# Causal attention: maxima dealt to the score steps by cost instead of four per step

## The chip, the core and the metric

The kernel runs on one core of a Trainium2 chip. A core has TensorE (PE: matmuls, results in PSUM), VectorE (DVE), ScalarE (ACT), GpSimd (POOL) and SyncE (SP), which here only issues transfers. Each has its own instruction stream, in order, and they wait for one another by semaphores. The metric is the device time of one execution in microseconds (us). Before the change it is 1529.54 us, the median of three runs (1526.26 to 1533.05).

## What is computed

The input is two sequences of 2048 tokens of width 256. They are normalised; one branch is causal attention with 16 heads of width 16 and rotary positions, the other a mixture of eight experts; the output is `x + s * g`. Cut to the part that the change touches:

```python
q = apply_rope(split(xn @ Wq.T + bq)); k = apply_rope(split(xn @ Wk.T + bk)); v = split(xn @ Wv.T + bv)
att = jnp.einsum('bhqd,bhkd->bhqk', q, k) / sqrt(16)
att = jnp.where(tril, att, -jnp.inf)
att = softmax(att, axis=-1)
y = jnp.einsum('bhqk,bhkd->bhqd', att, v)
s = y.reshape(b, t, d) @ Wo.T + bo
```

## The kernel before

There are four stages, one after the other: normalising, routing and projecting; the experts; the attention (`attend`); and the output projection (`finish`). The change lies in `attend`.

Attention works on 8 groups: two batches times four sets of four heads. In a group the queries are cut into four chunks j of 512 columns. Chunk j meets 4(j+1) blocks of 128 keys, so a group has 40 score steps, 320 in all. The softmax needs the maximum of each query's row before the exponential, and it is found in a pass of its own, ahead of the scores. In that pass queries stand on the partitions: one piece is 128 queries against up to 512 keys, 40 pieces per group, each for four heads (HG). A unit is one head of a piece: one matmul on PE into one of three PSUM banks p_m (MB), and one reduction on DVE: `tensor_reduce` (L1392) for blocks wholly below the diagonal, `tensor_tensor_reduce` with a mask (L1389) for the others, 128 to 512 columns wide. PE may make unit u only when DVE has read unit u-3 (`max_read`).

When a chunk's pieces are done, DVE folds and negates the maxima (neg_top, L1396), PE turns them by a transpose (L1462), DVE splits them into two parts (top_part, L1405 and L1406), and SP writes them by eight small transfers into two extra rows of the queries qs (`tops_in`, L1195). The score matmul then subtracts them itself, since the keys hold ones in these rows. PE waits for them at the first step of each chunk (`top_stored`).

A score step on PE is two pairs. A pair is a maximum, two score matmuls (p_s, L1443) that wait for ACT's exponential of the step before, and another maximum. Then follow the four values matmuls of the step two before (p_y, L1476). Units and scores of opposite halves of the array stand next to each other. In a step on the diagonal, scores and values are 512, 384, 256 or 128 columns wide, in this order; these with less than 512 are called narrow here. ACT takes two exponentials per step (L1355) and, three steps after a chunk's end, copies y (L1343). POOL masks the diagonal block (L1307, `cut`), and between these it mixes the experts' results, by step number, in the first 160 steps (groups 0 to 3). Values of diagonal steps wait for the mask (`p_cut`).

The order is fixed: in step gs four units of piece gs+22 (LAG) are made, one piece for one step, whatever their widths, and the transpose of a finished chunk stands behind the values. A group's first 22 pieces are made ahead of everything; the last 22 steps of the last group have none.

SP has one queue for all of this. It issues for each group, in blocks with waits between them, the twelve loads of the next group's heads, its values, y of each chunk (L1202), the maxima (L1195), and, in groups 4 and 7, loads of the softmax sums and stores of their inverse (L1036), which DVE makes (L1412).

## Time and profile before

| | |
|---|---|
| median of three runs | 1529.54 us |
| profiled execution, device time | 1535.05 us |
| its span | 1533.3 us |
| busy in the span | PE 89%, DVE 70%, ACT 52%, POOL 38% |
| attention's own prologue (552 to 605 us) | PE 46.8 of 53 us, DVE 51.5, TensorE clock 0.50 |
| attention steps (605 to 1454 us) | PE 808 of 849 us, DVE 676, ACT 556, POOL 375, clock 0.90 |
| last stage (1454 to 1533 us) | PE 43 of 79 us, DMA share 0.65, clock 0.76 |

Busy time of PE comprises matmuls that overlap one another, so a PE that is nearly always busy isn't at its peak. The clock is the share of 2.4 GHz granted to TensorE over the stretch; in single microseconds it is 1.00 or 0.50, and at the start of the steps it is 0.50 until 628 us. Exponentials of one step follow each other closely, so the start of one step's first exponential to that of the next is the step's period.

### The profile page before, as it was taken

To read this page: it belongs to the slowest core of one execution; us is meant where nothing else is said; L and a number is where in the kernel's file an instruction comes from. 1 tells how busy PE (TensorE), PEld (TensorE's weight loads), DVE (VectorE), ACT (ScalarE), POOL (GpSimd) and SP (SyncE) were. 2 spreads that over 40 slices of the span, in tenths; PEclk is the share of its full clock that TensorE was granted. 3 is DMA by queue.
4 is the path that set the end of the run, shared out by engine and by line. 5 is a ranking of instruction groups with operands and counts; after the bars stand their busy time and mean duration, and the time that the engine had idled before them with its cause. 6 is when DMAs were issued, how large, how long until landed. Compare 5 with 4: busy or idle time off the path is not lost. (4 is left out here: it accounts for less than half of the span.)

```text
span 1533.3 us, 23124 instructions
## 1 busy us (share of the span) xinstructions
PE 1361.9 (89%) x7826; PEld 784.4 (51%) x7826; DVE 1069.1 (70%) x2475; ACT 790.6 (52%) x1038; POOL 577.8 (38%) x611
## 2 busy tenths in 40 slices
PE   1868985999999969999999999899999999999855
PEld 1547774888888845434434343334434434443244
DVE  7478886444444359888887889787788888787043
ACT  1224553444444401675775676565665766667810
POOL 3734443222111021788787787771001010010123
PEclk9979997999999965898997999897887998799977
DMA  9689997343235222714615518327017026000166
GB/s 289 250 292 326 338 349 255 105 130 123 96 96 85 52 78 42 128 55 77 129 54 100 109 53 124 78 51 112 17 18 110 16 35 97 9 9 18 55 204 209
DMA packets 121745, 182.95 MB, mean 119 GB/s; under 512 B 12913, under 2 KB 78258, under 8 KB 118322
## 3 DMA queue, kind: packets, MB, share of 16 engines
q1 hardware_dynamic: 112434, 156.58, 39.4%
q0 software_dynamic: 9216, 25.18, 5.7%
q8 instruction: 50, 0.82, 0.2%
q14 instruction: 45, 0.37, 0.1%
HBM read 101.24 MB, written 75.76 MB: 115 GB/s over the span
## 5 line engine op out<-in xcount | busy, mean ns | idle before, releaser
L1355 ACT ACTIVATE probs<-p_s 128x1024 f32<-128x1024 f32 (+3 forms) x640 | 541.5, 895 | 340.1 <-PE p_s L1443 339.1
L1434 PE MATMUL p_m<-ks,qs 48*128 48x512 f32 (+3 forms) x1280 | 500.2, 475 | 44.7 <-DVE tops L1392 15.4
L1392 DVE TENSOR_REDUCE tops<-p_m 128x1 f32<-128x512 f32 x768 | 476.3, 683 | 87.2 <-PE p_m L1434 86.1
L1434 PEld LDWEIGHTS p_m<-ks,qs 48*128 48x128 f32 x1280 | 244.0, 208 | 401.3 <-DVE tops L1392 221.9
L1443 PE MATMUL p_s<-qs,ks 50*128 50x512 f32 (+3 forms) x1280 | 393.5, 436 | 3.2 <-ACT probs L1355 3.1
L1476 PE MATMUL p_y<-probs,vs 128*32 128x512 f32 (+3 forms) x2560 | 328.0, 588 | 5.3 <-POOL probs L1307 5.1
L1307 POOL TENSOR_SCALAR_AFFINE_SELECT probs<-probs 128x512 f32<-128x512 f32 x128 | 81.5, 637 | 488.5 <-ACT probs L1355 487.1
L1389 DVE CUSTOM_DVE_ANT_0 sifted<-p_m,after_row 128x384 f32<-128x384 f32 (+3 forms) x512 | 223.7, 486 | 28.9 <-PE p_m L1434 25.0
L1443 PEld LDWEIGHTS p_s<-qs,ks 50*128 50x128 f32 x1280 | 206.7, 203 | 31.9 <-ACT probs L1355 27.7
L944 DVE TENSOR_TENSOR hid_e<-p_eu,gelu_e 128x512 f32<-128x512 f32 x64 | 44.3, 692 | 119.5 <-ACT gelu_e L900 119.5
L511 POOL DMA_INDIRECT xb<-store,send x64 | 67.5, 1055 | 89.7 <-ACT q_high L541 64.8
L1476 PEld LDWEIGHTS p_y<-probs,vs 128*32 128x32 f32 x2560 | 52.5, 112 | 81.8 <-issue 64.1
L900 ACT ACTIVATE gelu_e<-p_eg 128x512 f32<-128x512 f32 x64 | 38.3, 598 | 97.1 <-PE p_eu L87 97.0
L87 PE MATMUL p_d<-w_h,hid_eh 128*128 128x256 f32 x256 | 72.6, 284 | 0.0
L1274 POOL DMA_INDIRECT got<-ob,fetch x64 | 65.8, 1029 | 17.2 <-issue 11.8
L87 PE MATMUL p_d<-w_h,hid_el 128*128 128x256 f32 x256 | 71.5, 279 | 0.0
L87 PE MATMUL p_d<-w_l,hid_eh 128*128 128x256 f32 x256 | 71.5, 279 | 0.0
L871 POOL TENSOR_TENSOR w_l<-w_first,w_h 128x2048 fp32r<-128x2048 f32 (+1 forms) x8 | 29.2, 3666 | 94.6 <-ACT w_h L916 82.9
L871 POOL TENSOR_TENSOR w_l<-w,w_h 128x2048 fp32r<-128x2048 f32 (+1 forms) x8 | 29.8, 3752 | 90.5 <-ACT w_h L916 83.1
L1290 POOL TENSOR_SCALAR part<-got,cw 128x256 f32<-128x256 f32 x64 | 58.7, 935 | 0.0
L948 DVE TENSOR_TENSOR hid_el<-hid_e,hid_eh 128x512 fp32r<-128x512 f32 x64 | 57.9, 904 | 0.7
L87 PE MATMUL p_eg<-xt_h,w_h 128*128 128x512 f32 x128 | 51.1, 399 | 0.0
(208 smaller groups left out, 1931.7 us busy)
## 6 DMA issues: line engine op xcount, KB each, us to landing
xb<-zeros SPq DMA_DIRECT2D x8, 1024.0 KB, 6.1
qkh<-q_high SPq DMA_DIRECT2D x32, 256.0 KB, 2.4
qkl<-q_low SPq DMA_DIRECT2D x32, 256.0 KB, 3.1
v<-v_out SPq DMA_DIRECT2D x8, 1024.0 KB, 6.5
rows<-xb SPq DMA_DIRECT2D x8, 1024.0 KB, 7.4
ob<-e_out SPq DMA_DIRECT2D x8, 1024.0 KB, 5.6
qs<-qkh SPq DMA_DIRECT2D x32, 256.0 KB, 7.8
ks<-qkh SPq DMA_DIRECT2D x32, 256.0 KB, 12.3
```

The source lines that it names most:

```text
L87: mm = pe.matmul(out, weights[a], moving[b], start=first and n == 0, stop=last and n == 2)
L511: nc.gpsimd.indirect_dma_start(a["xb"], bass.IndirectOffsetOnAxis(ap=send[:, k, t:t + 1], axis=0), xr_all[:, t, :], None).then_inc(sent, 16)
L871: nc.gpsimd.tensor_tensor(w_l[u][:, cols], w[u][:, cols], w_h[u][:, cols].bitcast(F32), ALU.subtract).then_inc(w_low, 1)
L1274: nc.gpsimd.indirect_dma_start(got[k][t % 2][:], None, a["ob"], bass.IndirectOffsetOnAxis(ap=keep["fetch"][:, k, t:t + 1], axis=0)).then_i ...
L1290: st.mark(g.tensor_scalar(part[k][:], got[k][t % 2][:], cw[:, 2 + k, t:t + 1], None, ALU.mult))
L1307: g.affine_select(own, own, [[0, HG], [1, P]], ALU.is_ge, zero, 0, -1).then_inc(p_cut, 1)
L1355: s_.activation(probs[gs % DEEP][:, 2 * r:2 * r + 2, 0:w], p_s[r][:, :, 0:w], ACT.Exp).then_inc(p_ready, 1)
L1389: v.tensor_tensor_reduce(sifted[unit % SIFT][:, 0:w], p_m[unit % MB][:, 0:w], after_row[:, CH - w:CH], 1.0, LOW, ALU.add, ALU.max, top).th ...
L1392: v.tensor_reduce(top, p_m[unit % MB][:, 0:w], AX.X, ALU.max).then_inc(max_read, 1)
L1434: t_.matmul(out[:, 0:w], qs[u][rows, p, t * P:(t + 1) * P], ks[u][rows, p, c * CH:c * CH + w]).then_inc(max_made, 1)
L1443: return t_.matmul(out[:, 0:CH - skip], ks[g % 2][rows, p, k * P:(k + 1) * P], qs[g % 2][rows, p, j * CH + skip:(j + 1) * CH])
L1476: mm = t_.matmul(p_y[h * R:(h + 1) * R, skip:CH], vs[g % 2][:, k, h * R:(h + 1) * R], probs[gs % DEEP][:, h, 0:CH - skip], start=(k == 0), ...
```

## The change

The steps and the pieces of all groups are now lists over chunks q of the whole program (0 to 31). In the last group the chunks come in falling order, 3, 2, 1, 0. All units, the transposes among them (h equal to HG), form one list UNITS. Each has a cost, 128 columns more than its width; each step has a weight, 128 more than the width of its scores. A step takes as many units as keep the units' cost ahead of the steps' weight by a lead of 0.53 group, which in the last group melts to 0.1. `need` forces the units up to a chunk's transpose to be made at least five steps before the chunk's first step. There are still 1280 maxima and 32 transposes; 91 units instead of 90 are made before the first step.

In the new order a step has 0 to 9 units. In a group such as the second, full steps have mostly four 512-wide units or five or six of which some are narrower, and narrow steps three, three and two (384, 256, 128 columns), with one more or a transpose here and there. In the last group a step has mostly two or three, two steps have six (step 291) and nine (step 303), and the last unit, a transpose, stands in step 311.

SP issues step by step: one load of the next group's heads per step for twelve steps, then the values; maxima in the step in which their transpose is made; y four steps after its chunk's end; sums at the ninth and inverse at the 31st step of groups 4 and 7. DVE makes the second reciprocal after all its units.

The core of the diff:

```diff
-        LAG = 22
-        STEPS = [(j, i) for j in range(CPB) for i in range(TC * (j + 1))]
-        MAXES = [(j, TC * j + r, c) for j in range(CPB) for r in range(TC) for c in range(j + 1)]
+        CHUNKS = [(g, j) for g in range(len(GROUPS)) for j in (range(CPB) if g + 1 < len(GROUPS) else reversed(range(CPB)))]
+        STEPS = [(q, k) for q, (g, j) in enumerate(CHUNKS) for k in range(TC * (j + 1))]
+        PIECES_M = [(q, TC * j + r, c) for q, (g, j) in enumerate(CHUNKS) for r in range(TC) for c in range(j + 1)]
...
+        SPLIT = False
+        EARLY = 5
+        LEAD, LAST_LEAD = 0.53, 0.1
...
+        for n in range(ALL + 1):
+            if n < ALL:
+                UNITS += [(n, h) for h in range(HG)]
+            if n - 1 in END:
+                TURN[PIECES_M[n - 1][0]] = len(UNITS)
+                UNITS.append((n - 1, HG))
+        cost = [P + maximum_width(n) if h < HG else CH for n, h in UNITS]
+        per_group = sum(cost) / len(GROUPS)
+        weight = [P + CH - score_skip(gs) for gs in range(ALL)]
+        need = [max((TURN[q] + 1 for q in range(len(CHUNKS)) if FIRST[q] <= gs + EARLY), default=0) for gs in range(ALL)]
...
+            return LEAD - max(passed - len(GROUPS) + 1, 0.0) * (LEAD - LAST_LEAD)
...
+            while done < len(UNITS) and (spent + cost[done] / 2 < (passed + lead(passed)) * per_group or done < need[max(gs, 0)]):
+                spent += cost[done]
+                done += 1
+            until.append(done)
...
@@ sync
+            for gs in range(ALL):
+                g, s = divmod(gs, S)
+                if g + 1 < len(GROUPS) and s < PIECES:
+                    if gs:
+
+                        sp.wait_ge(s_made, 2 * gs)
+                    heads(g + 1, s, s + 1)
...
+                for q in range(len(CHUNKS)):
+                    if TURN[q] in units_of(gs):
+                        tops_in(q)
+                if gs >= 4 and gs - 4 in END:
+                    y_out(END.index(gs - 4))
...
+                    if gs == (NG * (b + 1) - b) * S + 30:
                         sp.wait_ge(inv_ready, b + 1)
                         for hg in range(NG - b):
                             inv_out(sp, a, inverse[b][hg * HG * C:(hg + 1) * HG * C], hg, b, C, inv_stored[b])
...
@@ vector
-                for b in range(B):
-                    if n == (NG * S + LAG + ENDS[2] - 2, ALL)[b]:
-                        dve.wait_ge(sums_loaded[b], 16 * (H - HG * b))
-                        v.reciprocal(inverse[b][:], sums[b][:]).then_inc(inv_ready, 1)
+            dve.wait_ge(sums_loaded[1], 16 * (H - HG))
+            v.reciprocal(inverse[1][:], sums[1][:]).then_inc(inv_ready, 1)
...
@@ tensor
-            def pair(gs, n, r):
+            def pair(gs, r, units):
 
-                if n < ALL:
-                    maximum(n, 2 * r)
+                if units:
+                    unit(units[0])
                 if gs:
                     pe.wait_ge(p_ready, 2 * (gs - 1) + r + 1)
-                score(gs, 2 * r + 1)
-                score(gs, 2 * r).then_inc(s_made, 1)
-                if n < ALL:
-                    maximum(n, 2 * r + 1)
+                first = 1 - UNITS[units[0]][1] % 2 if units else 1
+                score(gs, 2 * r + first)
+                score(gs, 2 * r + 1 - first).then_inc(s_made, 1)
+                for u in units[1:]:
+                    unit(u)
```

The program of PE at the end of the second group, before: the last two of its narrow steps (scores 256 and 128 wide). p_m are maxima, p_s scores, p_y values.

```order
L1434 MATMUL p_m<-ks,qs 128x384
L1443 MATMUL p_s<-qs,ks 128x256 x2
L1434 MATMUL p_m<-ks,qs 128x384 x2
L1443 MATMUL p_s<-qs,ks 128x256 x2
L1434 MATMUL p_m<-ks,qs 128x384
L1476 MATMUL p_y<-probs,vs 32x512 x4
L1434 MATMUL p_m<-ks,qs 128x512
L1443 MATMUL p_s<-qs,ks 128x128 x2
L1434 MATMUL p_m<-ks,qs 128x512 x2
L1443 MATMUL p_s<-qs,ks 128x128 x2
L1434 MATMUL p_m<-ks,qs 128x512
L1476 MATMUL p_y<-probs,vs 32x384 x4
```

And after, at the same place:

```order
L1452 MATMUL p_m<-ks,qs 128x512
L1497 MATMUL p_y<-probs,vs 32x512 x4
L1452 MATMUL p_m<-ks,qs 128x512
L1465 MATMUL p_s<-qs,ks 128x256 x2
L1452 MATMUL p_m<-ks,qs 128x512
L1465 MATMUL p_s<-qs,ks 128x256 x2
L1497 MATMUL p_y<-probs,vs 32x512 x4
L1452 MATMUL p_m<-ks,qs 128x512
L1465 MATMUL p_s<-qs,ks 128x128 x2
L1452 MATMUL p_m<-ks,qs 128x512
L1465 MATMUL p_s<-qs,ks 128x128 x2
L1497 MATMUL p_y<-probs,vs 32x384 x4
```

Four maxima stood in each of these steps; now two stand in each, and the narrower ones are made elsewhere.

PE in the last group, before: the last maxima, steps of scores and values alone, and the last transpose (p_m<-ident_f,neg_top).

```order
L1434 MATMUL p_m<-ks,qs 128x512
L1476 MATMUL p_y<-probs,vs 32x512 x4
L1443 MATMUL p_s<-qs,ks 128x512 x4
L1476 MATMUL p_y<-probs,vs 32x512 x4
L1462 MATMUL p_m<-ident_f,neg_top 128x128
```

After, the step with nine units (step 303) and the steps behind it:

```order
L1452 MATMUL p_m<-ks,qs 128x512
L1465 MATMUL p_s<-qs,ks 128x512 x2
L1452 MATMUL p_m<-ks,qs 128x512 x3
L1452 MATMUL p_m<-ks,qs 128x128 x2
L1465 MATMUL p_s<-qs,ks 128x512 x2
L1452 MATMUL p_m<-ks,qs 128x128 x2
L1456 MATMUL p_m<-ident_f,neg_top 128x128
L1497 MATMUL p_y<-probs,vs 32x512 x4
L1465 MATMUL p_s<-qs,ks 128x512 x4
L1497 MATMUL p_y<-probs,vs 32x512 x4
L1465 MATMUL p_s<-qs,ks 128x384 x4
L1497 MATMUL p_y<-probs,vs 32x512 x4
```

Maxima now go on far into the last group, and the transpose stands directly behind the ninth unit, followed by steps with few or none.

SP at the end of the stage, before: y<-, maxima (qs<-top_part) and inverse.

```order
L1202 DMA yt<-y 128x512 [waits y_ready]
L1195 DMA qs<-top_part 1x4x128 [waits max_read]
L1195 DMA qs<-top_part 1x4x128 x7
L1202 DMA yt<-y 128x512 [waits y_ready]
L1036 DMA inv<-inverse 8x256 [waits inv_ready]
L1036 DMA inv<-inverse 8x256 x11
L1046 DMA y_first<-yt 128x1x512 [waits inv_stored0]
L1047 DMA inv_first<-inv 128x1x512
L1046 DMA y_first<-yt 128x1x512
L1047 DMA inv_first<-inv 128x1x512
L1254 DMA wo<-in_woT 128x2x256
```

After, in the same stretch:

```order
L1234 DMA yt<-y 128x512 [waits y_ready]
L1226 DMA qs<-top_part 1x4x128 [waits max_read]
L1226 DMA qs<-top_part 1x4x128 x7
L1036 DMA inv<-inverse 8x256 [waits inv_ready]
L1036 DMA inv<-inverse 8x256 x11
L1226 DMA qs<-top_part 1x4x128 [waits max_read]
L1226 DMA qs<-top_part 1x4x128 x7
L1234 DMA yt<-y 128x512 [waits y_ready] x2
L1046 DMA y_first<-yt 128x1x512 [waits inv_stored0]
L1047 DMA inv_first<-inv 128x1x512
```

The twelve stores of inverse, which wait for DVE's reciprocal, have moved ahead of the last eight transfers of maxima.

## Rows read from the trace of the kernel before

**Rows 1.** Windows cut at groups; columns: us, busy (count) of each engine, clock, DMA, GB/s.
```profile
711.00:817.00 106.00, 101.99 (x646) 42.76 (x646) 89.90 (x237) 69.49 (x84) 84.57 (x105) 0.92 0.46 92
1254.00:1365.00 111.00, 107.31 (x642) 46.01 (x642) 89.61 (x236) 69.58 (x84) 10.15 (x16) 0.85 0.29 46
1365.00:1451.00 86.00, 80.72 (x550) 29.27 (x552) 44.84 (x100) 68.30 (x84) 9.46 (x15) 1.00 0.11 33
```

**Rows 2.** Timeline, a full step: start, length, engine, line, work, idle before.
```profile
1298.90 2.48 DVE L1392 TENSOR_REDUCE tops<-p_m 128x1 f32<-128x512 f32 x4 [0.21 <-PE p_m L1434]
1300.07 1.07 PE L1476 MATMUL p_y<-probs,vs 128*32 128x512 f32 x8
1301.60 0.69 DVE L1389 CUSTOM_DVE_ANT_0 sifted<-p_m,after_row 128x512 f32<-128x512 f32 x1 [0.21 <-PE p_m L1434]
```

**Rows 3.** Timeline of ACT: last steps of the seventh group.
```profile
1352.87 1.94 ACT L1355 ACTIVATE probs<-p_s 128x1024 f32<-128x1024 f32 x2 [0.65 <-PE p_s L1443]
1355.21 1.94 ACT L1355 ACTIVATE probs<-p_s 128x1024 f32<-128x1024 f32 x2 [0.40 <-PE p_s L1443]
1357.85 1.51 ACT L1355 ACTIVATE probs<-p_s 128x768 f32<-128x768 f32 x2 [0.70 <-PE p_s L1443]
1360.44 1.09 ACT L1355 ACTIVATE probs<-p_s 128x512 f32<-128x512 f32 x2 [1.08 <-PE p_s L1443]
1362.90 0.67 ACT L1355 ACTIVATE probs<-p_s 128x256 f32<-128x256 f32 x2 [1.37 <-PE p_s L1443]
1365.56 1.94 ACT L1355 ACTIVATE probs<-p_s 128x1024 f32<-128x1024 f32 x2 [2.00 <-PE p_s L1443]
```

**Rows 4.** Windows at half clock, four of the eight in the stage.
```profile
717.70:734.20 16.50, 16.50 (x78) 7.38 (x79) 10.33 (x25) 7.01 (x9) 15.31 (x19) 0.50 0.67 112
959.20:969.40 10.20, 6.13 (x30) 2.99 (x31) 3.04 (x5) 2.59 (x4) 7.58 (x9) 0.52 0.68 174
1099.20:1120.00 20.80, 20.80 (x98) 10.01 (x99) 12.30 (x37) 10.65 (x14) 0.63 (x1) 0.51 0.07 20
1260.00:1277.00 17.00, 17.00 (x80) 7.71 (x80) 10.97 (x26) 7.13 (x10) 1.27 (x2) 0.50 0.57 81
```

**Rows 5.** Timeline of ACT: third to ninth step, groups 1 and 3.
```profile
715.94 0.60 ACT L1355 ACTIVATE probs<-p_s 128x512 f32<-128x512 f32 x1
737.13 1.94 ACT L1355 ACTIVATE probs<-p_s 128x1024 f32<-128x1024 f32 x2 [0.58 <-PE p_s L1443]
...
929.28 0.60 ACT L1355 ACTIVATE probs<-p_s 128x512 f32<-128x512 f32 x1
944.89 1.94 ACT L1355 ACTIVATE probs<-p_s 128x1024 f32<-128x1024 f32 x2 [0.76 <-PE p_s L1443]
```

**Rows 6.** Timeline of ACT: first steps of the last group without maxima.
```profile
1410.52 3.86 ACT L1355 ACTIVATE probs<-p_s 128x1024 f32<-128x1024 f32 x4 [0.53 <-PE p_s L1443]
1414.54 3.37 ACT L1355 ACTIVATE probs<-p_s 128x1024 f32<-128x1024 f32 x4 [0.17 <-PE p_s L1443]
1418.39 1.08 ACT L1355 ACTIVATE probs<-p_s 128x512 f32<-128x512 f32 x2 [0.48 <-PE p_s L1443]
1419.76 0.66 ACT L1355 ACTIVATE probs<-p_s 128x256 f32<-128x256 f32 x2 [0.28 <-PE p_s L1443]
1421.16 3.77 ACT L1355 ACTIVATE probs<-p_s 128x1024 f32<-128x1024 f32 x4 [0.75 <-PE p_s L1443]
```

**Rows 7.** Timeline: last transfers of maxima, reciprocal, stores of inverse.
```profile
1412.46 1.73 DVE L1412 RECIPROCAL inverse<-sums 96x256 f32<-96x256 f32 x1
1412.56 4.90 SPq L1195 DMA_DIRECT2D qs<-top_part  x8
1425.84 4.04 SPq L1036 DMA_DIRECT2D inv<-inverse  x12
```

**Rows 8.** DMA issues of the page: KB each, us from issue to landing.
```profile
yt<-y SPq DMA_DIRECT2D x32, 256.0 KB, 2.0
```

**Rows 9.** Timeline: PE's weight load behind a late mask.
```profile
963.27 0.20 PEld L1476 LDWEIGHTS p_y<-probs,vs 128*32 128x32 f32 x8 [5.38 <-POOL probs L1307]
```

More of the change, by code:

```diff
@@ new lines, in pair, with values @@
+                score(gs, 2 * r + first)
+                score(gs, 2 * r + 1 - first).then_inc(s_made, 1)
+                for u in units[1:]:
+                    unit(u)
+            def values(gs, r):
+                q, k = STEPS[gs]
+                skip = score_skip(gs)
+                whole = skip > 0 or k == 0 or not SPLIT
+                if whole and r == 0:
+                    return
+                if r == 0 or whole:
+                    if diagonal(gs):
+                        pe.wait_ge(p_cut, cuts(gs))
+                    else:
+                        pe.wait_ge(p_ready, 2 * gs + 2)
+                if k == 0 and q:
+                    pe.wait_ge(y_ready, q)
+                first, last = (skip, CH) if whole else (r * CH // 2, (r + 1) * CH // 2)
@@ L1475, in values @@
                 for h in range(HG):
[L1476 to L1478 removed]
+                    mm = t_.matmul(p_y[h * R:(h + 1) * R, first:last], vs[group_of(gs) % 2][:, k, h * R:(h + 1) * R],
+                                   probs[gs % DEEP][:, h, first - skip:last - skip], start=(k == 0), stop=(gs in END))
@@ L1480, in _ @@
+                if r == 1:
+                    mm.then_inc(pv_done, 1)
             pe.wait_ge(c_loaded, 16 * 2)
             pe.wait_ge(rows_set, 2)
-            pe.wait_ge(in_loaded[0], 16 * PIECES)
-            for n in range(LAG):
-                for h in range(HG):
-                    maximum(n, h)
-                if turn_after(n):
-                    turn(n)
+            for u in range(until[0]):
+                unit(u)
             pe.wait_ge(rows_set, 4)
             for gs in range(ALL):
-                n = gs + LAG
-                g, j, k = at_step(gs)
-                if n < ALL and n % S == 0:
-                    pe.wait_ge(in_loaded[n // S % 2], 16 * PIECES * (n // S // 2 + 1))
+                q, k = STEPS[gs]
@@ L1496, in _ @@
                 if k == 0:
-                    pe.wait_ge(top_stored[j], TOPS * (g + 1))
+                    pe.wait_ge(top_stored[q % CPB], TOPS * (q // CPB + 1))
+                units = units_of(gs)
                 for r in range(2):
-                    pair(gs, n, r)
-                if gs % S == 2:
-                    pe.wait_ge(v_loaded[g % 2], 16 * (g // 2 + 1))
-                if gs >= 2:
-                    values(gs - 2)
-                if turn_after(n):
-                    turn(n)
@@ L1507, in _ @@
-            values(ALL - 2)
-            values(ALL - 1)
+                    pair(gs, r, units[:(len(units) + 1) // 2] if r == 0 else units[(len(units) + 1) // 2:])
+                    if gs % S == 2 and r == 0:
+                        pe.wait_ge(v_loaded[group_of(gs) % 2], 16 * (group_of(gs) // 2 + 1))
+                    if gs >= 2:
+                        values(gs - 2, r)
+            for gs in range(ALL - 2, ALL):
+                for r in range(2):
+                    values(gs, r)
```

239 lines of the change are left out of this document (104 added, 135 removed).

## The prediction

> **What bounds the kernel now.** I read the page first, then windows cut at the groups of the attention stage, then its timeline. The stage runs from about 605 to 1454 us of a span of 1533.3 us, and nothing outside it is changed except its own prologue's bookkeeping. In it TensorE (PE) is busy almost throughout, VectorE (DVE) about 85%, ScalarE (ACT) about 65% of a group [rows 1]. The reader should see two limits there. In a step in which both the score blocks and the four maxima are 512 wide, the period is 2.70 us (1298.90 to 1301.60): DVE needs 2.48 us for the four maxima and then waits 0.21 us, since the next maximum stands on PE behind the 1.07 us of values [rows 2]. In a step whose score block is narrow, the maxima are still four, mostly 512 wide: from start to start 2.59, 2.46 and 2.66 us for 384, 256 and 128 columns, ACT then waiting 1.1 to 2.0 us for PE, which waits for DVE. A full step with narrow maxima (256 wide here) takes only 2.34 us [rows 3]. So the work of DVE is dealt badly: too much to narrow steps, too little to some full ones.
>
> The third reading is the clock. It was granted in full except in stretches at half (1.2 instead of 2.4 GHz), of 10 to 21 us each. Four of eight are shown [rows 4]; the others begin near 823, 1038, 1154 and 1318 us and look like the first. Five of the eight (717.7, 824, 1038.6, 1154.6, 1260) begin in the third step of a group, where six of seven steps in a row are narrow; two (1099, 1318) after the narrow steps of the third chunk; one (959.2) when PE stood 5.4 us for a mask on GpSimd (POOL) [rows 9]. In group 1 the clock fell, in group 3 at the same place it did not: the third to eighth steps took 21.2 us (715.94 to 737.13) and 15.6 us (929.28 to 944.89) [rows 5]. That is 5.6 us for one fall. Groups 1 to 6 take 654 us, 109 each (711 to 1365.56); group 1 less its fall is 100.4. So 654 - 6 x 100.4 = 52 us, or 6.5 us for each of eight falls.
>
> **Dealing the maxima by cost.** The same 1280 maxima are made. By the order of the new kernel a group has 28 steps with a full score block, mostly with four 512-wide maxima or five or six narrower ones, and 12 narrow steps with three, three and two (at 384, 256, 128) where four stood. Full steps: 21 at 2.70 us [rows 2] and 7, just behind narrow ones, whose values are narrow too, at DVE's 2.48 us: 56.7 + 17.4 = 74.1. Narrow steps: three maxima are 3 x 0.62 = 1.86 us of DVE, and with the 1.07 us of values and two shortened score pairs I take 2.0; two maxima, 1.24 us, with 0.85 us of values, 1.4. Four chunks: 4 x (2.0 + 2.0 + 1.4) = 21.6. With 0.4 us for each of four transposes, now ahead of the values: 97.3 us against 100.4. I take 2.6 us per group, over seven groups -18 us. The bounds: DVE alone needs about 24 x 2.48 for the undiagonal maxima, 26 for the diagonal, 3 for the turns, 89 us per group, so at best -77 us; at the other end the steps with five or six units, which stand behind three banks, eat the gain and 1 us more per group: +7.
>
> **Masks on POOL.** In the first four groups POOL is busy 84.6 of 106 us, in the later ones 10 [rows 1]. A diagonal step's values wait for its mask, and that stands behind POOL's mixing work, by step number about 2.0 us per step. Four narrow steps need 8.0 + 4 x 0.64 = 10.6 us of POOL and now last 8.1, not 10.2. The two steps by which values lag hide some 3.5 us of it; where six of seven steps are narrow POOL falls some 5 us behind. I take 2 us for each of groups 1 to 3: +6 us (0 to +15).
>
> **Falls of the clock.** The seven falls without a hole come where PE streams least: few columns of scores and values, DVE setting the pace. These steps now last 1.4 to 2.0 instead of 2.5 to 2.7 us with the same values in them, so PE does more per microsecond just there. I expect six of eight falls to go, among them that of 959, since the loads of the next group, issued in bursts before, are now issued one per step, and POOL's late input (a transfer in that burst) should be on time. 6 x 6.5 = -39 us; the bounds are all eight, -52, and 0 or more. TensorE at half clock from before the stage until 628 us stays.
>
> By the Trainium skill, "TensorE: Matmul & The Clock Gate", section "Part 1: The HAM clock gate", activity releases the throttle, and an idle TensorE gets it back. The trace agrees only in part: it recovers while busy, but seven of the eight falls come with PE busy and not idle. If idleness alone counted, dealing would save no fall.
>
> **The last group.** Before, its first 18 steps carry maxima and the last 22 none: the latter go at ACT's pace, 4.02 us for two full steps, 1.37 to 1.40 us for narrow ones [rows 6], the group 85 us in all. Now two or three maxima stand in nearly each step to the 31st: I take 2.2 us for such a full step, between 2.01 (none) and 2.34 (four small ones). 22 at 2.2, four without at 2.0, and two with bursts (six and nine units, where `need` forces them) at 3.5 and 4.3: 64.2. Twelve narrow ones by rows 6: 17.2, and 1.2 for copies of y: 82.6 us, -2.4. The falling order then makes two waits. Chunks 2 and 1 need their maxima in the qs rows four steps after their turn: 1.1 us of DVE, 4.90 us for eight issues and some 2.0 us to land, as y's transfers do [rows 7, 8], 8.0 against 1.0 + 6.7 us of steps: 0.3 us each. The last chunk is worse, as the SP order shows: DVE's reciprocal comes after all units, and SP waits for it before the twelve stores of inverse, and only then issues the last eight transfers of maxima. 1.1 + 1.74 + 4.04 + 4.90 + 2.0 = 13.8 us against 8.7 us of steps: PE stands 5.1 us. Before, the reciprocal ran too, but nothing stood behind it. The stall idles PE, and may add a fall; I take +1. The last group: -2.4 + 0.6 + 5.1 + 1 = +4 us (-3 to +12). The first loads of the final stage are issued later too, just before the end; their cover is the final stage's own issue chain, cost 0 to 3, I take 0.
>
> **Sum.** -18 + 6 - 39 + 4 = -47 us on the profiled execution of 1535.05 us (span 1533.3): 1488. The median of the runs shown, 1529.54, is 5.5 us below it, about one fall; so I predict 1482 us.
>
> **The rivals.** A, the forecast: falls largely go. 50%.
> B: POOL's masks hold PE in groups 0 to 3, holes of 2 to 3 us come with them and the falls there stay (four or five), those of the later groups go. For it: POOL's 80% and the hole at 963 [rows 9]. Against: three quarters of the holes are covered by the lag. 1482 + 3 x 6.5 = 1502. 18%.
> C: the falls keep their number, because they don't hang on the width of the steps: groups 3 and 7 had the same row of steps and no fall, so the relation is loose. Then 1529.5 - 18 + 6 + 4 = 1521, or 1515 without POOL's part. The skill's idle rule named above would give this too. 22%.
> D, slower: the maxima of each group's widest chunk land too late. Turn to use is four steps, now 8.1 instead of 10.2 us, and 1.5 us of the turn's own step; the path is 8.0. It decides once the path is over 9.6 us, by other transfers in the queue. A hole of 2 us with a fall behind it costs 8.5; in all seven groups with the old falls kept that is 1521 + 60 = 1581, and in three 1547. 10%.
>
> **Numbers.** A to C hold nine tenths; B and C reach to 1521, A's good end with all falls gone and POOL free is 1482 - 13 - 6 = 1463, and DVE's bound lies below that. I give 1458 to 1525. About 0.5% (7.6 us) can be told from no change, so faster means below 1521.9: A, B and most of C, 0.83; same: the rest of C, 0.08; slower 0.09.
>
> **What would show it.** Narrow steps of 2.0, 2.0 and 1.4 us from exponential to exponential, ACT's waits in them under 1 us; full steps still at 2.7; groups of 97 us where the clock is full; at most three stretches of half clock between 640 and the end; in the first four groups waits of PE for POOL; in the last group the twelve stores of inverse ahead of the last transfers, and PE standing about 5 us before the last chunk. Wrong it would be if the half-clock stretches stay as many, if PE stands for top_part at each fourth chunk, or if full steps with five or six maxima take well over 3 us.

## The result: slower, because TensorE's clock falls twice as often

The changed kernel takes 1587.32 us (median of four runs, 1583.92 to 1592.65) against 1527.9 us: 1.0387 times the time of the kernel before, 95% interval 1.0343 to 1.0431. The forecast was 1482 us, with a range to 1525. Its profiled execution has a span of 1588.3 us, 55.0 more than before. By the start of the first and last exponentials in both traces they lie here: groups 0 to 6 803.4 us instead of 760.2 (+43.2), the last group 88.1 instead of 85.1 (+3.0), all behind the last exponential's start 92.7 instead of 82.7 (+10.0), what is ahead of the steps -1.3. Executions of one and the same kernel differ here by up to 3.7%, so medians are compared with medians, and a trace stands for one execution.

The page of the kernel after: busy us and share, then the granted clock in 40 slices (9 is full).

```profile
PE 1403.6 (88%) x7826; PEld 801.9 (50%) x7826; DVE 1073.4 (68%) x2475; ACT 797.0 (50%) x1038; POOL 577.0 (36%) x611
PEclk9789996999999855896896887896687999999777
```

Windows cut at groups 1, 2, 4, 6 and 7 (the second, third, fifth, seventh and last; columns as in [rows 1]):

```profile
719.00:835.00 116.00, 109.50 (x646) 47.05 (x644) 90.22 (x236) 70.65 (x84) 84.23 (x105) 0.82 0.38 82
835.00:956.00 121.00, 115.09 (x648) 48.49 (x648) 90.67 (x238) 70.46 (x84) 84.84 (x106) 0.79 0.37 81
1071.00:1196.00 125.00, 121.89 (x644) 51.68 (x642) 91.85 (x237) 70.77 (x84) 11.39 (x19) 0.71 0.26 45
1303.00:1407.00 104.00, 99.86 (x639) 40.85 (x639) 89.95 (x204) 69.93 (x84) 10.19 (x17) 0.95 0.31 52
1407.00:1496.00 89.00, 81.16 (x556) 29.96 (x558) 45.34 (x132) 68.15 (x84) 9.86 (x16) 0.93 0.05 17
```

DVE's busy time in a group is what it was (90 us), the length is not, and it goes with the clock column: 104 us at 0.95, 125 us at 0.71. Counting the microseconds at half clock in the trace from 640 us to the last exponential, the kernel before has eight falls and 140 us, this one 18 falls and 255 us. Three of them, one from each kind of place:

```profile
845.00:872.00 27.00, 27.00 (x124) 11.90 (x124) 16.62 (x39) 13.06 (x16) 17.16 (x22) 0.50 0.68 129
1128.00:1166.00 38.00, 37.70 (x162) 16.26 (x155) 22.66 (x74) 16.22 (x21) 2.54 (x4) 0.51 0.02 8
1210.00:1227.00 17.00, 17.00 (x72) 6.69 (x73) 9.95 (x26) 7.57 (x10) 1.27 (x2) 0.51 0.81 134
```

The clock is at 0.50 or 0.51 with PE busy all but 0.3 us, as in three of the four windows of [rows 4], but for up to 38 us at a time.

Where the clock was full, narrow steps became shorter and others longer. ACT's timeline in group 6, the last three steps (narrow) and then the seventh to ninth (start of one step to start of the next):

```profile
1401.92 1.59 ACT L1377 ACTIVATE probs<-p_s 128x768 f32<-128x768 f32 x2 [0.83 <-PE p_s L1465]
1404.38 1.09 ACT L1377 ACTIVATE probs<-p_s 128x512 f32<-128x512 f32 x2 [0.87 <-PE p_s L1465]
1405.99 0.66 ACT L1377 ACTIVATE probs<-p_s 128x256 f32<-128x256 f32 x2 [0.53 <-PE p_s L1465]
1407.55 3.77 ACT L1377 ACTIVATE probs<-p_s 128x1024 f32<-128x1024 f32 x4 [0.90 <-PE p_s L1465]
...
1316.45 1.97 ACT L1377 ACTIVATE probs<-p_s 128x1024 f32<-128x1024 f32 x2
1319.49 1.02 ACT L1377 ACTIVATE probs<-p_s 128x1024 f32<-128x1024 f32 x1 [1.06 <-PE p_s L1465]
1322.79 1.94 ACT L1377 ACTIVATE probs<-p_s 128x1024 f32<-128x1024 f32 x2 [1.07 <-PE p_s L1465]
```

The narrow steps take 2.46, 1.61 and 1.56 us where they took 2.59, 2.46 and 2.66 [rows 3]. The steps with six units (1316.45) and five (1319.49) take 3.04 and 3.30 us. Of the 28 full steps of a group twelve have five or six units. Three of them stand together, the 19th to 21st; here they are in group 5, at full clock, before and after, each time with the start of the step behind them:

```profile
1198.68 1.94 ACT L1355 ACTIVATE probs<-p_s 128x1024 f32<-128x1024 f32 x2 [0.66 <-PE p_s L1443]
1201.05 1.94 ACT L1355 ACTIVATE probs<-p_s 128x1024 f32<-128x1024 f32 x2 [0.43 <-PE p_s L1443]
1203.52 1.94 ACT L1355 ACTIVATE probs<-p_s 128x1024 f32<-128x1024 f32 x2 [0.53 <-PE p_s L1443]
1205.97 1.51 ACT L1355 ACTIVATE probs<-p_s 128x768 f32<-128x768 f32 x2 [0.52 <-PE p_s L1443]
```

```profile
1246.21 2.19 ACT L1377 ACTIVATE probs<-p_s 128x1024 f32<-128x1024 f32 x2 [0.76 <-PE p_s L1465]
1249.85 1.94 ACT L1377 ACTIVATE probs<-p_s 128x1024 f32<-128x1024 f32 x2 [1.44 <-PE p_s L1465]
1253.11 2.08 ACT L1377 ACTIVATE probs<-p_s 128x1024 f32<-128x1024 f32 x2 [1.32 <-PE p_s L1465]
1256.11 1.51 ACT L1377 ACTIVATE probs<-p_s 128x768 f32<-128x768 f32 x2 [0.93 <-PE p_s L1465]
```

They took 2.37, 2.47 and 2.45 us and now take 3.64, 3.26 and 3.00.

A group at full clock can be put together from the shortest time of each of its 40 steps in groups 1 to 6. Group 6 has to be left out of it from the 19th step on: it makes the last group's maxima there, which come in falling order, so its 19th to 21st steps have four units each instead of six, six and five and take 2.77, 2.53 and 2.64 us. So taken, a group without falls is 100.2 us, and was 99.8. With all of group 6 in it the sum would be 96.2 us and look like a gain. The sum is good to 1 or 2 us: e2_rising below, with the same dealing in these groups, has 101.8. So the dealing gained nothing at full clock that can be seen; what the narrow steps gave, the twelve full ones with five and six units took.

The 43 us are in the clock. In groups 0 to 6 the changed kernel was at half clock for 269 us, with the first 26 us of the stage, the kernel before for 163. Seven groups of 100.2 us leave 102 us of its 803.4, and seven of 99.8 leave 62 of 760.2: in both 0.38 us for each microsecond at half clock. By this estimate, which counts the waits for masks with the clock, 40 of the 43 us are falls and 3 the dealing.

The end of the stage, SP, PE and ACT in order of time:

```profile
1476.10 1.73 DVE L1432 RECIPROCAL inverse<-sums 96x256 f32<-96x256 f32 x1
...
1477.86 4.19 SPq L1036 DMA_DIRECT2D inv<-inverse  x12
...
1482.10 4.90 SPq L1226 DMA_DIRECT2D qs<-top_part  x8
...
1488.08 1.22 PE L1465 MATMUL p_s<-qs,ks 50*128 50x512 f32 x4 [3.96 <-DMA qs<-top_part]
...
1488.98 3.56 ACT L1377 ACTIVATE probs<-p_s 128x1024 f32<-128x1024 f32 x4 [4.99 <-PE p_s L1465]
...
1493.44 0.65 SPq L1046 DMA_DIRECT2D y_first<-yt  x1
...
1498.58 0.33 SPq L1234 DMA_DIRECT2D yt<-y  x1
...
1505.64 1.28 ACT L1609 ACT_TABLE_LOAD   x1 [7.13 <-PEq L1059]
```

The twelve stores of inverse stand ahead of the last maxima, and PE stands until 1488.08 (3.96 us idle for them, ACT 4.99); the clock is at half from 1487 on. Then y's last store, issued at 1498.58, lies behind 1.4 MB of loads for the next stage issued from 1493.44, and the next stage starts 7.06 us after it, where it was 2.49 before (1453.20 to 1455.69). The next stage itself took 82.7 instead of 77.6 us. Its kernel lines are the same, and in the sixteen kernels below it takes 74.4 to 80.6 us, with either end of the attention (76.5 with the end of the change and equal dealing), so these 5 us need not be the change's.

### The profile page after: what moved, and what is told of

It reads as the page before. It is cut to its first block and busy times, and to the rows that moved or that the text cites. A ratio compares the mean times of both kernels' runs of the same rounds, so it can differ in the third digit from the quotient of the medians.

```text
span 1588.3 us, 23125 instructions
## 1 busy us (share of the span) xinstructions
PE 1403.6 (88%) x7826; PEld 801.9 (50%) x7826; DVE 1073.4 (68%) x2475; ACT 797.0 (50%) x1038; POOL 577.0 (36%) x611
## 5 line engine op out<-in xcount | busy, mean ns | idle before, releaser
L1377 ACT ACTIVATE probs<-p_s 128x1024 f32<-128x1024 f32 (+3 forms) x640 | 547.9, 896 | 383.9 <-PE p_s L1465 379.9
L1418 DVE TENSOR_REDUCE tops<-p_m 128x1 f32<-128x512 f32 x768 | 483.1, 683 | 123.8 <-PE p_m L1452 120.3
L1452 PE MATMUL p_m<-ks,qs 48*128 48x512 f32 (+3 forms) x1280 | 515.6, 496 | 40.9 <-DVE tops L1415 13.9
L1452 PEld LDWEIGHTS p_m<-ks,qs 48*128 48x128 f32 x1280 | 253.8, 218 | 444.7 <-DVE tops L1418 258.8
L1465 PE MATMUL p_s<-qs,ks 50*128 50x512 f32 (+3 forms) x1280 | 423.1, 459 | 6.1 <-DMA qs<-top_part 4.0
L1497 PE MATMUL p_y<-probs,vs 128*32 128x512 f32 (+3 forms) x2560 | 352.9, 629 | 11.0 <-POOL probs L1331 10.8
L1465 PEld LDWEIGHTS p_s<-qs,ks 50*128 50x128 f32 x1280 | 216.4, 215 | 30.2 <-ACT probs L1377 16.1
L1497 PEld LDWEIGHTS p_y<-probs,vs 128*32 128x32 f32 x2560 | 54.1, 115 | 91.6 <-issue 56.9
L1298 POOL DMA_INDIRECT got<-ob,fetch x64 | 65.8, 1029 | 17.2 <-issue 11.8
L1599 PE MATMUL p_o<-wo,y_in 128*128 128x256 f32 x96 | 32.8, 518 | 21.0 <-DVE y_in L1620 21.0
```

The costliest lines, as they stand in the source:

```text
L1298: nc.gpsimd.indirect_dma_start(got[k][t % 2][:], None, a["ob"], bass.IndirectOffsetOnAxis(ap=keep["fetch"][:, k, t:t + 1], axis=0)).then_i ...
L1377: s_.activation(probs[gs % DEEP][:, 2 * r:2 * r + 2, 0:w], p_s[r][:, :, 0:w], ACT.Exp).then_inc(p_ready, 1)
L1418: v.tensor_reduce(top, p_m[u % MB][:, 0:w], AX.X, ALU.max).then_inc(max_read, 1)
L1452: t_.matmul(p_m[u % MB][:, 0:w], qs[g % 2][rows, p, t * P:(t + 1) * P], ks[g % 2][rows, p, c * CH:c * CH + w]).then_inc(max_made, 1)
L1465: return t_.matmul(p_s[h // 2][:, h % 2, 0:CH - skip], ks[g % 2][rows, p, k * P:(k + 1) * P], qs[g % 2][rows, p, j * CH + skip:(j + 1) * CH])
L1497: mm = t_.matmul(p_y[h * R:(h + 1) * R, first:last], vs[group_of(gs) % 2][:, k, h * R:(h + 1) * R], probs[gs % DEEP][:, h, first - skip:la ...
```

## Experiments

All are compared with the kernel before on the same chip, where its median was 1521.3 to 1528.9 us, so the ratio and not the median is to be compared between rows. "Clock" is the mean granted clock of a whole execution, lowest and highest of all executions and, in brackets, that of the profiled one. Half clock and falls are counted in the profiled execution, from 640 us to the last exponential; groups 0 to 6 are from the same trace. "Undisturbed" is the sum over 40 steps of the shortest of groups 1 to 6, from the 19th step on of groups 1 to 5; a step disturbed in all of them still counts too much in it.

| | median us | ratio (95%) | clock | falls | half clock us | groups 0-6 | undisturbed |
|---|---|---|---|---|---|---|---|
| before | 1527.9 | 1 | 0.877-0.916 (0.900) | 8 | 140 | 760.2 | 99.8 |
| the change | 1587.3 | 1.039 (1.034-1.043) | 0.853-0.857 (0.853) | 18 | 255 | 803.4 | 100.2 |
| e1_equal | 1532.8 | 1.005 (0.996-1.013) | 0.892-0.917 (0.917) | 8 | 89 | 737.6 | 98.8 |
| e2_rising | 1583.1 | 1.038 (1.032-1.045) | 0.851-0.863 (0.863) | 20 | 256 | 803.8 | 101.8 |
| e3_mixspread | 1596.4 | 1.043 (1.035-1.052) | 0.837-0.851 (0.849) | 19 | 297 | 818.8 | 103.6 |
| e4_twice | 1572.7 | 1.030 (1.023-1.037) | 0.910-0.932 (0.923) | 6 | 58 | 800.2 | 109.7 |
| e5_by_width | 1532.4 | 1.007 (1.002-1.011) | 0.877-0.911 (0.894) | 12 | 130 | 741.4 | 100.4 |
| e6_by_step | 1582.2 | 1.033 (1.025-1.041) | 0.854-0.875 (0.854) | 17 | 255 | 812.6 | 101.0 |
| e7_equal_rising | 1528.2 | 0.997 (0.992-1.001) | 0.886-0.913 (0.900) | 7 | 103 | 741.7 | 99.0 |
| e8_before_twice | 1541.3 | 1.012 (1.007-1.017) | 0.915-0.934 (0.934) | 4 | 29 | 757.3 | 104.4 |
| e9_thin | 1530.6 | two runs | 0.879-0.901 (0.901) | 9 | 112 | 730.8 | 97.1 |
| e10_six | 1690.3 | 1.109 (1.099-1.118) | 0.812-0.822 (0.812) | 14 | 448 | 894.9 | 112.5 |
| e11_width_filled | 1514.1 | 0.989 (0.981-0.997) | 0.900-0.929 (0.914) | 7 | 79 | 741.5 | 100.1 |
| e12_before_filled | 1516.7 | 0.995 (0.991-0.998) | 0.891-0.927 (0.891) | 8 | 173 | 773.4 | 100.4 |
| e13_capped | 1541.8 | 1.008 (1.001-1.014) | 0.876-0.908 (0.878) | 17 | 201 | 777.0 | 99.5 |
| e14_capped_rising | 1528.3 | 1.004 (0.999-1.008) | 0.879-0.914 (0.879) | 14 | 207 | 772.9 | 100.8 |
| e15_capped_mix | 1504.7 | 0.986 (0.976-0.996) | 0.907-0.935 (0.907) | 7 | 80 | 740.6 | 99.7 |
| e16_width_mix | 1509.9 | 0.990 (0.979-1.001) | 0.880-0.915 (0.909) | 9 | 101 | 736.8 | 98.5 |

Where the profiled clock stands at one end of its range, the trace has more or less half clock than the kernel usually has: more in e6, e10, e12, e13, e14 and e15, less in e1, e2, e8 and e9.

**Which part of the change.** e1_equal: four units in every step again.

```diff
-        LEAD, LAST_LEAD = 0.53, 0.1
+        LEAD, LAST_LEAD = 0.55, 0.1
-        cost = [P + maximum_width(n) if h < HG else CH for n, h in UNITS]
+        cost = [1 if h < HG else 0 for n, h in UNITS]
-        weight = [P + CH - score_skip(gs) for gs in range(ALL)]
+        weight = [1 for gs in range(ALL)]
```

> The changed kernel with one part undone: four units in every step again whatever their widths (cost 1 per maximum, weight 1 per step, lead 22 steps). Falling order, melting lead, one load per step and the late inverse stay. Theory A (the dealing by cost puts five or six units, which wait for banks, into steps whose values are thin or late, and these are where the clock falls): the falls go back to about eight, half-clock time between 640 us and the last step from about 250 to about 140 us; groups 0 to 6 take 760 us instead of 803; total about 1587 - 43 = 1544, the rest being the end (3 + 10 us). Theory B (the transfers issued step by step cause the falls): the falls stay at about 18 and the time stays near 1580. Theory C (GpSimd's late masks): falls in groups 0 to 3 alone go, about 1565.

Measured 1533, groups 0 to 6 at 737.6 us: the loss is in the dealing, not in the transfers issued step by step. Its page, of the execution with the highest clock of its four, shows the clock back:

```profile
PEclk9979997999999975799899999997999989999678
```

e2_rising: cost dealing kept, `range(CPB)` in all groups, LAST_LEAD 0.53.

> The changed kernel with the last group's chunks in rising order and the lead kept at 0.53 to the end; the dealing by cost stays. All theories: groups 0 to 6 as in the changed kernel (803 us). The end alone is tested: no wait of 5 us for the last maxima, as the reciprocal and the stores of inverse come many steps earlier; the last group 85 us instead of 88 (with the last 18 steps without maxima at ScalarE's pace). If the 10 us lost behind the last exponential come from y's last store standing behind the loads of the final stage, they stay, since these loads are still issued only after the last step but one: total about 1583. If they come from the stall, they go too: about 1573.

1583, and 80.3 us behind the last exponential instead of 92.7: the stall and the late y store go with the new end (y's last store at 1504.36, next stage at 1506.84). But this trace had a fall of 17 us in its last group (91.6 us), so the whole stays within the other's interval. The 1583 us were foretold for a late store that stays; it doesn't stay, so the number is luck.

e5_by_width and e6_by_step each undo half of the dealing: the former has every weight 1, the latter every maximum's cost 1.

> The changed kernel with half of the dealing: units dealt by their width (cost kept), but every step of equal weight, so narrow steps keep three to six units and the amount of DVE work per step is even. What the equal dealing gave back (groups 0 to 6 from 803 to 738 us, 64 us of it) is split by this run and its sister. Theory A1 (the harm is in bursts of five and six units): bursts stay, in narrow steps too, so most of the loss stays: 1575. Theory A2 (the harm is in taking units away from narrow steps, which leaves PE with little to stream and makes the full steps the longer): it goes: 1535.

> The other half: every unit costs the same, steps weighted by the width of their scores, so a full step gets four or five units and a narrow one four, three and two whatever their widths. Theory A1 (bursts): up to five 512-wide units in a step, nine to ten such steps in a group: as bad or worse than the change, 1585 to 1600. Theory A2 (narrow steps left thin): as bad as the change, 1580. If it is fast (1535), the harm needs the maxima's widths: six narrow maxima bunched in one step.

1532 and 1582: the harm is in weighting the steps by the width of their scores. Dealing by the maxima's own width costs 0.7%, with an interval that begins at 0.2%. This pair doesn't tell A1 (bursts) from A2 (thin narrow steps), as the expectations said it would, since weighting the steps makes both. e5 still has steps of six units, but in groups 0 to 5 none above 17 x 128 columns of maxima; the change has one or two of 20 in each of the first seven groups, e6 several.

e7_equal_rising: `e1` with the end of the kernel before.

> The changed kernel with four units in every step, rising order and a constant lead: what is left of the change is the issue of transfers step by step and the transposes inside the pairs. The equal dealing alone gave 1524 to 1542, with 92 us in the last group and y's last store 4.6 us late behind the loads of the final stage and a wait for the last maxima. If these are the price of falling order and melting lead, this one takes 10 to 15 us less: 1518, at or below the kernel before (1528). If the new transfers cost something by themselves: above 1528.

1528, the kernel before again (0.992 to 1.001). The 10 to 15 us expected from the end did not show in the medians; its trace had 24 us of half clock in the last group.

**Bursts or thin steps.** Both start from e7. e9_thin:

```diff
+        QUOTA = {P: 3, 2 * P: 3, 3 * P: 2}
+        LESS = {u for gs in range(ALL) if score_skip(gs) for u in units_of(gs)[QUOTA[score_skip(gs)]:]}
...
+            return min(w, P) if u in LESS else w
```

> Equal dealing in rising order (1528 us, seven falls, 103 us at half clock), with one thing of the change added: in narrow steps the units beyond three, three and two (384, 256, 128 wide) are made only 128 columns wide, so part of the maxima is left out and the full steps stay at four. Narrow steps get as thin as in the change, without any burst elsewhere. Theory A2 (thin narrow steps alone bring the clock down): falls rise to 14 or more, half-clock time to 200 us or more, groups 0 to 6 stay near 740 us in spite of the missing work. Theory A1 (bursts of five and six units in full steps do it): falls at most seven, groups 0 to 6 shorter by some 5 us each: 705.

e10_six:

```diff
                 UNITS += [(n, h) for h in range(HG)]
+                if n % 4 == 1:
+                    UNITS += [(n, h) for h in (2, 3)]
```

> Equal dealing in rising order, with the other thing added: every fourth step carries six units, two of them a repeat of maxima already made (on TensorE and VectorE both), so narrow steps stay as full as before and bursts of six stand in ten steps of a group. The repeated work itself costs up to 10 x 1.2 us per group, so groups 0 to 6 take 790 to 830 us at any rate, and the clock is what is read. A1: falls rise to 14 or more, half-clock time to 200 us or more. A2: falls and half-clock time as in equal dealing (seven, 103 us) or less.

Thin narrow steps left the clock about as it was in the profiled execution (112 us at half clock against 103), though PE had less to do; its other execution took 1548 us at a clock of 0.879, so this rests on little. Six units in every fourth step brought 448 us at half clock, in 14 falls of up to 65 us. But e10 also makes 20 more maxima in each group on both engines (a group undisturbed takes 112.5 us), so it doesn't tell a burst from VectorE being the limit for longer. Groups 0 to 6 took 731 and 895 us, where 705 or 740 and 790 to 830 had been expected. The slices of e10:

```profile
PEclk9799989999998557965966966965966966966977
```

What a burst does to PE's work is seen at the seventh step of group 5 in the traces of the change and of e1, on PE's timeline (start, length, what ran, idle before it and what ended it). First the changed kernel, whose clock fell at 1210:

```profile
1208.03 0.43 PE L1497 MATMUL p_y<-probs,vs 128*32 128x128 f32 x8
...
1208.39 0.32 PE L1452 MATMUL p_m<-ks,qs 48*128 48x128 f32 x1
...
1208.80 0.32 PE L1452 MATMUL p_m<-ks,qs 48*128 48x128 f32 x1
...
1209.39 0.53 PE L1452 MATMUL p_m<-ks,qs 48*128 48x128 f32 x2 [0.27 <-DVE tops L1418]
...
1209.94 0.74 PE L1452 MATMUL p_m<-ks,qs 48*128 48x512 f32 x2
...
1210.61 1.94 PE L1497 MATMUL p_y<-probs,vs 128*32 128x512 f32 x8
```

And with equal dealing, where it did not:

```profile
1149.59 0.43 PE L1497 MATMUL p_y<-probs,vs 128*32 128x128 f32 x8
...
1149.94 0.50 PE L1452 MATMUL p_m<-ks,qs 48*128 48x512 f32 x1
...
1150.37 0.54 PE L1452 MATMUL p_m<-ks,qs 48*128 48x512 f32 x2
...
1151.29 0.44 PE L1452 MATMUL p_m<-ks,qs 48*128 48x512 f32 x1
...
1151.65 1.06 PE L1497 MATMUL p_y<-probs,vs 128*32 128x512 f32 x8
```

From the thin 128-wide values to the next full ones it is 2.06 us with equal dealing (1149.59 to 1151.65) and 2.58 us in the changed kernel (1208.03 to 1210.61). Six units stand before them instead of four, and wait for a bank (0.27 us idle before the pair), while they are 1536 columns wide together instead of 2048: PE has less to stream in a longer time. That this is what brought the clock down here is argued from the one place; the runs with maxima made twice, below, test the general form of it. Five 512-wide units in a step, as in the eighth, keep DVE for 3.1 us.

e13_capped: the changed kernel with no step above the cost of four wide maxima, forced ones aside; e14_capped_rising is the same in rising order.

```diff
-            while done < len(UNITS) and (spent + cost[done] / 2 < (passed + lead(passed)) * per_group or done < need[max(gs, 0)]):
+            while done < len(UNITS) and (spent + cost[done] / 2 < (passed + lead(passed)) * per_group
+                                         and (gs < 0 or spent + cost[done] - begun <= HG * (P + CH)) or done < need[max(gs, 0)]):
```

> The changed kernel with one limit: outside the forced units no step takes more cost than four 512-wide maxima have (4 x 640). Steps with five 512-wide maxima are gone (3.3 us each where the clock was full), what they carried goes to the narrow steps behind; steps with six or seven units, most of them 128 to 384 wide, remain. If the loss is in steps whose VectorE work is over that of four wide maxima: half-clock time from about 250 to 120 us, groups 0 to 6 from 803 to about 735 us, 1525 to 1540 in all. If the number of units is what counts: falls at the seventh, 19th, 20th and 25th steps stay, 1570 to 1580.

> The same limit in rising order with the lead kept to the end, for a version that beats both: last group 85 to 90 us, no stall, y's last store in time. By the first case above 1505 to 1515, by the second 1570.

1542 and 1528: the limit alone gives back some 46 of the 59 us lost. In groups 0 to 5 of e13 eight steps still have five to seven units, but none is above 16 x 128 columns, so the size of a step's VectorE work counts for more than the number of units. The trace of e13, one of its executions with the lowest clock, doesn't reach what was expected (201 us at half clock and 777 in groups 0 to 6, against 120 and 735), and e14 missed its 1505 to 1515. In the trace of e13 groups 4 to 6 take 104, 102 and 109 us, groups 1 to 3, with the mixing, 114, 124 and 113.

**POOL's masks.** e3_mixspread: `MIX_STEPS = 9`.

> The changed kernel with GpSimd's mixing of the experts' results spread over nine steps per tile instead of five (steps 0 to 287 instead of 0 to 159). Theory C (the falls at the fourth step of groups 1, 2 and 3 follow a mask that comes 1.5 us late): these three falls go, PE's waits for the mask drop from 28 us to below 8, groups 1 to 3 become like group 6 (104 to 108 us instead of 115 to 121), together -20 to -30 us: 1560. Theory A alone: waits go, but the falls at steps 13 and 23 to 26 of groups 0 to 3 stay and others take the place of those at step 3; -5 to -10 us: 1580.

It failed as a test. PE's loads waited for masks as long as before (17.6 us against 17.2), as the mixing now stood before masks in all groups; the falls left the fourth step of groups 1 to 3 but came elsewhere (at steps 1, 19 and 27). e15_capped_mix takes the mixing out of the narrow steps instead:

```diff
-                t, turn = divmod(gs, MIX_STEPS)
-                if t < NT:
+                t, turn = divmod(sum(score_skip(s) == 0 for s in range(gs)), MIX_STEPS)
+                if t < NT and score_skip(gs) == 0:
```

> The capped dealing in rising order with GpSimd's mixing done only in steps with a full score block, so that it stands before no mask of a narrow step. In the capped run the first groups still had falls at the fourth step (groups 1 to 3: 114 to 124 us) where a mask came up to 1.7 us late, while groups 4 to 6, in which GpSimd does not mix, took 102 to 109. If the late masks bring these falls: TensorE's waits for the mask (19 us) nearly go, groups 1 to 3 become 102 to 109, 30 us less in all: about 1500. If not: waits go, falls stay, 1520 to 1530.

1505 against e14's 1528 (0.986 and 1.004 times the kernel before), the intervals apart. The traces have 80 and 207 us at half clock, though that of e14 is its lowest in clock; over all executions but the lowest of each, the clock is 0.916 to 0.935 against 0.897 to 0.914. e15 has no fall at the fourth step of groups 1 to 3, e14 had two. Waits of PE's loads for masks (us in total, times, longest), in the change, in e14 and in e15:

```profile
PEld p_y L1497 <- POOL probs L1331: 17.2, 25, 1.7
```

```profile
PEld p_y L1499 <- POOL probs L1333: 13.8, 28, 1.7
```

```profile
PEld p_y L1499 <- POOL probs L1333: 8.8, 19, 1.7
```

From e14 to e15 the waits went down by a third and didn't vanish. So where GpSimd's mixing stands is a second cause, shown with the bursts capped; that it acts by the late masks fits, and is not shown apart, since the edit also spreads the mixing over more steps.

**Work for PE that nobody needs.** e4_twice makes maxima twice in the change, in narrow steps, the two behind them and all of five or more units; e8_before_twice does so in the narrow steps of the kernel before. The core of e4:

```diff
+                    if twice:
+                        t_.matmul(p_m[u % MB][:, 0:w], qs[g % 2][rows, p, t * P:(t + 1) * P],
+                                  ks[g % 2][rows, p, c * CH:c * CH + w])
```

> The changed kernel in which PE makes each maximum twice over (the same matmul into the same bank, the first result overwritten) in narrow steps, the two steps behind them, and all steps of five and more units: PE is given work just where it waits for DVE. Theory A in its general form (the clock falls where PE streams too little between two values; it isn't the number of units by itself): the half-clock time shrinks from about 250 to under 120 us, and the time falls by up to 40 us in spite of 0.2 us more per doubled maximum where PE is the limit: 1550. If the falls come from something else than PE's activity (power, transfers, chance): the falls stay, and the time rises to 1590 to 1610.

> The kernel before, with each maximum made twice over (same matmul, same bank) in narrow steps alone, where PE waits for DVE: work for PE that nobody needs. If the clock falls where PE streams too little, the five falls at the third step of a group and the two at the 24th go: half-clock time from 140 to below 40 us, and the time falls by 30 to 45 us: 1490. If PE's activity in these steps doesn't set the clock: falls as before, time 1528 to 1540.

The clock answered as foretold: 255 to 58 us and 140 to 29 us at half clock, and over all executions a clock of 0.910 to 0.932 against 0.857 at most in the change, and of 0.915 to 0.934 against 0.913 at most in the kernel before on the same chip. The time did not (1550 and 1490 expected, 1573 and 1541 measured): the repeats took as much or more (an undisturbed group 100.2 to 109.7 and 99.8 to 104.4 us). That the clock follows what PE does is shown by it, and that maxima alone, without values, are enough for it; that it can be bought this way is not. In fewer steps:

> A version meant to beat both kernels: units dealt by their width with steps of equal weight (94.5 us for a group without falls, the least so far), rising order and constant lead as before the change (last group 85 us, no stall, y's last store in time), and maxima made twice over in the steps 2, 3, 4, 6 and 7 of each group, where the clock fell. If the filling works as in the earlier run (140 to 29 us of half clock) the falls at the start of the groups go and cost is 1 to 2 us per group: groups 0 to 6 at 690 to 700 us and 1480 in all. If falls only move to the next thin stretch: 1515 to 1530.

> The kernel before with maxima made twice over only in the second to fourth step of each group (12 units), just where five of its eight falls began. Cost by the earlier run about 0.3 us for each such step, 7 us in all; the falls at the third step should go (5 x 5.6 us) and those at the 14th and 24th stay: 1528 - 28 + 7 = 1507. If the fall only comes a few steps later instead: 1530 to 1540.

1514 and 1517, 1.1 and 0.5% below the kernel before, where 1480 and 1507 were expected. The 94.5 us that e11 started from was taken over all of groups 1 to 6; without the later steps of group 6 it is 100.4. And e16_width_mix, the same dealing as e11 without repeats and with the mixing of e15, is as fast:

> Units dealt by width, steps of equal weight, rising order, constant lead, nothing made twice, mixing in full steps only. The same dealing in falling order took 741 us for groups 0 to 6 and had 97 us in the last group; rising order should give 85 to 90 there and y's last store in time. Masks were hardly waited for in it, so the mixing should change little: 1515 in all, the gain being that of the end. If making maxima twice was what brought the earlier filled version to 1514, this one is at 1525 to 1530.

1510: so e11's gain need not be the repeats'. e15, e11 and e12 are the versions whose intervals lie wholly below the kernel before, by 1.4, 1.1 and 0.5%.

## Why the prediction was wrong

- **Falls of the clock** (six of eight go, -39 us): this step failed, and its sign. Instead half clock went from 140 to 255 us, some 40 us more of time by the estimate above, masks included. The prediction looked at the narrow steps alone, where the falls of before began, and took each to be thin because its maxima kept it long. That the dealing lengthens other steps, with no more scores and values in them, stood in the sum only as "bounds"; full steps of well over 3 us were named as a sign of being wrong, and came. The falls of after begin at the fourth, seventh, 14th, 15th, 19th and 24th to 27th steps and twice in the last group. Thirteen of the 18 begin within one step of a step with five or six units, but more than half of all steps are that near, so the place alone shows little; e1, e6 and e13 show it.
- **The dealing's own gain** (97.3 us for an undisturbed group, -18 in all): failed too, +3. The narrow steps came near the 2.0, 2.0 and 1.4 us (1.9, 2.2 and 1.96 at a group's start, 2.5, 1.6 and 1.56 at its end). But 28 full steps were priced at 2.70 or 2.48 us as if all had four units; twelve have five or six and take up to 3.6 us. The worse end of the stated bounds, +7, was the nearer one.
- **Masks on POOL** (+6): the waits rose from 8.7 to 17.2 us of PE's loads and from 5.1 to 10.8 us of its matmuls, so the size of the waits was near. What a wait brings, a fall in each of groups 1 to 3, was rival B; e15 against e14 gives 24 us for the mixing in the capped kernel.
- **The last group** (+4): right, +3.0, with the stall where the order of SP put it, ACT 4.99 and PE 3.96 us against 5.1.
- **The first loads of the final stage** (0): missed. Hidden was their issue, not what lies behind them in the queue: y's last store, 4.6 us. The final stage's own 5.1 us stood in no term.
- Rival D had the right side with the wrong place: apart from the last chunk PE stood for maxima 0.6 us in the whole stage. Rival C's count of unchanged falls was too low as well. No rival was that dealing itself makes falls.

By the Trainium skill, "TensorE: Matmul & The Clock Gate", section "A second HAM failure mode: psum-queue depth-cycling", frequent small idle gaps between groups of matmuls that cycle through PSUM banks make the clock oscillate between its two levels. The traces here agree in kind: in groups 0 to 6 of the change PE waits at most 0.4 us for one of its three banks, and the clock falls. They don't show that such gaps made the difference: in all they are 17.0 us there and 19.2 in the kernel before, and PE is idle for 36.2 and 33.6 us of these groups.

Open: why the clock falls at one place and not at another. More work for PE keeps it up (e4, e8), weighting the steps brings it down (e6 against e1), a cap gives most of it back (e13), but which stretch of PE's work decides is not shown, nor which share of the 40 us is bursts and which masks, since each makes the other's holes longer. That e1 and e7 have 89 and 103 us at half clock, against 140 before, with medians the same, is at least in part the choice of the execution: the other three of e1 have clocks of 0.892 to 0.905, as the kernel before has.

## What to carry to other kernels

Where TensorE runs near its limit with small waits, price a reordering by the steps that it lengthens as well as by those that it shortens: at full clock the two came out even here, and the lengthened kernel was at half clock for longer. Cap what a step may take before weighting steps; here that returned most of the loss. When a group is put together from the shortest of each step, take only groups with the same order: one group with another order would make a gain of over 3 us out of none. Compare the granted clock of all executions before reading one trace for falls. Give a last store its place in the queue ahead of the next stage's loads, and look up what stands behind any wait that a queue takes.

## What the runs showed of the hardware

- TensorE's clock fell to half while PE was busy nearly all the time, and stayed there for up to 38 us (group 4 of the change, PE busy for 37.7 of them) and up to 65 us in the six-unit kernel.
- PE's idle time didn't tell how long the clock was at half: in groups 0 to 6 PE was idle for 33.6 us in the kernel before, 36.2 in the change and 33.4 in the six-unit kernel, whose traces have 140, 255 and 448 us at half clock from 640 us to the last exponential.
- The same matmul made twice kept the clock up: 29 us of half clock instead of 140.
- A microsecond at half clock cost about 0.38 us (an estimate, from groups 0 to 6 of both kernels).
- A 256 KB store issued behind some 1.4 MB of loads in the same queue held up the next stage by 7.06 us instead of 2.49.
